# Scatters, a Wo load and Wq splits at other places of their queues, and the turn of the scaled queries in the middle of the output products of the block in front

## The chip, the cores and the metric

The program runs on one core of one Trainium2 chip. The metric is device time in microseconds (us) of one execution; lower is better. Engines: PE (TensorE, matrix products and transposes), DVE (VectorE), ACT (ScalarE), POOL (GpSimd) and SP (SyncE, which issues most DMAs). Each engine works through its own list of instructions in order; engines wait for each other by semaphores.

## What is computed

A transformer block in fp32 on x of 4 x 1024 tokens of width 512: linear attention with 16 query heads and 4 key heads, then 32 routed experts and a shared one. Cut to what matters:

```python
sq, sk = elu(q) + 1, elu(k) + 1              # q = ln(x) @ Wq.T + bq, 16 heads of 128
kv   = einsum('bhsd,bhse->bhde', sk, v)      # one 128x128 state for each key head
norm = einsum('bhsd,bhd->bhs', sq, sk.sum(2))
attn = einsum('bhsd,bhde->bhse', sq, kv) / (norm[..., None] + EPS)
x = x + layernorm(attn.reshape(b, s, H * D) @ Wo.T)
x = x + layernorm(experts(layernorm(x)) + shared(layernorm(x)))   # top 4 of 32, at most 256 tokens each
```

The attention's products with the state and with Wo are taken together: for each head the kernel makes kv times Wo once, a matrix M, and then output = (scaled sq) times M.

## The kernel before

fp32 products are done as three products of split operands (high part, rest): high*high, low*high, high*low. The helper `three` (L64 to L68) issues them, so most product rows have the lines L66, L67 and L68. A split takes two engines: ACT copies the high part, then DVE or POOL subtracts it from the source to give the low part.

The attention (`phase_attention`) walks over chunks c of 512 tokens (eight of them, and two steps more to drain), in each over 4 groups g of heads, in each over 4 tiles t. One such step is a **slot**, numbered s = 16c + 4g + t, and n = 4c + g. Every engine has a function `slot(c, g, t)` that writes its share of the step in a fixed order, by hand; there is no scheduler.

- **PE** (`slot` at L1171): the query product of s (one bias product at L1075, then 12 products with Wq; its first row marks the slot's start in the trace), small products of the routing, `key_values` at t = 3, then the output product of block s - 2 (`output`, 12 products, a_out_ps), then `turn_query(s - 1)`, four transposes (L1094) that turn the scaled queries into a_tr_ps, then the products of the next key tile. In even chunks (`makes(n)`) the slot also makes the group's M: parts 0 at t = 0, 1 and 2 at t = 1, 3 at the head of t = 2 (`make`, a_ka_ps or a_kb_ps).
- **ACT** (`slot` at L619): exp and relu of the query product (`queries`, L566 and L568), the high part of Wq (`wq_high`, L536, chunk 0 only), the issue of a load of raw Wo (`load_wo`, L541, which waits until POOL has split an earlier one), the high part of M (`state_high`, L561), of Wo (`wo_high`, L548) and of the turned queries (`queries_high`, L573).
- **DVE** (`slot` at L962): `queries` (L733) finishes elu + 1, `normal` (L743 four times, L748, L750, L752) works out the norm and scales the queries, `state_low` (L728) and `queries_low` (L758) are the low parts of M and of the turned queries, L820 the statistics of a layernorm, L671 to L681 those of the next key tile.
- **POOL** (`slot` at L462): `wo_low` (L430) and `wq_low` (L423) the low parts of Wo and Wq, `residual` (L437), `keys_low` (L418), a power for layernorms (L413, L468, L472), and the scatters of tokens to the experts' slots (L445), 16 for each chunk, dealt out over slots by the table SCATTERS: at (group, tile) it issues the scatters from the first number up to the second.

The output of block s - 2 reads the turned queries of s - 2 (a_st, both parts), the turn of s - 1 reads the queries that DVE's `normal` scaled in the slot before.

Of the kernel before, what the change touches and what calls it, by code (L numbers as in the profile page):

```python
# [35 lines left out]
HPG = H // G  # L36
# [43 lines left out]
SCATTERS = {(0, 1): (0, 4), (0, 2): (4, 8), (0, 3): (8, 12), (1, 0): (12, 16)}  # L80
# [3 lines left out]
def phase_attention(nc, d, x1, x2, slots, kept):  # L84
# [4 lines left out]
    with ExitStack() as ctx:  # L89
# [111 lines left out]
        def live(s):  # L201
            return 0 <= s < LIVE
# [10 lines left out]
        def makes(n):  # L213
            return n < NCH * G and (n // G) % 2 == 0

        def made(n):
            return 4 * (n // (2 * G)) + n % G
# [186 lines left out]
        def _(pool):  # L404
# [57 lines left out]
            def slot(c, g, t):  # L462
                n, m = c * G + g, key_tile(c, g)
# [15 lines left out]
                if t >= 1 and makes(n):  # L479
                    wo_low(made(n) * HPG + t + 2)  # L480
                if n < G - 1 and t >= 1:
                    for i in ([KC * (n + 1) + t - 1] if t < 3 else [KC * (n + 1) + 2, KC * (n + 1) + 3]):
                        wq_low(i)
                if m is not None and t == 1 and m + 1 < NT:
                    reciprocal_deviation(m + 1)
# [11 lines left out]
        def _(act):  # L497
# [121 lines left out]
            def slot(c, g, t):  # L619
# [8 lines left out]
                if n < G - 1 and t >= 1:  # L628
                    for i in ([KC * (n + 1) + t - 1] if t < 3 else [KC * (n + 1) + 2, KC * (n + 1) + 3]):
                        wq_high(i)  # L630
                if makes(n):
                    load_wo(made(n) * HPG + t + 3)
                if t == 1 and makes(n):
                    state_high(n, 1, ka_ps)
                    wo_high(made(n) * HPG + 3)
# [4 lines left out]
                if e1 is not None and (g, t) == (2, 2):  # L640
                    keep_turned_norm(e1, 2, kb_ps)
                if m is not None and t == 2:
                    keys_high(m)
# [12 lines left out]
                if live(s - 1):  # L656
                    queries_high(s - 1)
# [10 lines left out]
        def _(dve):  # L668
# [293 lines left out]
            def slot(c, g, t):  # L962
# [41 lines left out]
                if m is not None and t == 3:  # L1004
                    state(m)
                if live(s):
                    normal(s)
# [4 lines left out]
                if live(s - 1):  # L1012
                    queries_low(s - 1)
# [9 lines left out]
        def _(pe):  # L1023
# [73 lines left out]
            def output(s):  # L1097
# [7 lines left out]
                for i, j in enumerate((3, 0, 1, 2) if t == TPC - 1 else (0, 1, 2, 3)):  # L1105
# [8 lines left out]
                    if t == TPC - 1 and i == 0:  # L1114
                        last.then_inc(t_ms, 1)
                last.then_inc(t_out, 1)
# [54 lines left out]
            def slot(c, g, t):  # L1171
# [57 lines left out]
                if live(s - 1):  # L1229
                    turn_query(s - 1)  # L1230
# [679 lines left out]
```

## Time and profile before

| what | value |
|---|---|
| time, three runs | 1973.97, 1970.99, 1969.49 us (median 1970.99) |
| profiled execution, its own time | 1974.54 us |
| its span, first to last instruction | 1972.7 us |
| mean granted clock of PE | 0.946 |
| PE busy | 1773.3 us (90% of the span) |
| DVE busy | 1310.9 us (66%) |
| POOL busy | 682.0 us (35%) |
| ACT busy | 679.9 us (34%) |

The attention's slots run from 99.5 us to the end of the drain at about 1.3 ms; the experts and the shared expert follow. The 2 us between time and span lie around the span. A row of a timeline gives start, duration, engine, line, operation, output and inputs, and in brackets how long the engine sat idle before it and what ended that wait; an x2 row groups two instructions. The clock is a share of full speed: 1.0 is 2.4 GHz, half is 1.2 GHz.

### The profile page before, as it was taken

How to read it: one execution, taken by the hardware profiler on the slowest of the kernel's cores; microseconds unless marked ns; L12 is line 12 of the kernel's file. 1: busy time of each engine (PE TensorE's matmuls, PEld its weight loads, DVE VectorE, ACT ScalarE, POOL GpSimd, SP SyncE). 2: the span in 40 equal slices, each digit the busy share in tenths (PEclk: the TensorE clock that was granted, in tenths of full speed). 3: DMA queues.
4: the chain of work that ended last, by engine and by line, in shares of the span. 5: the costliest groups of instructions: out<-in, count | busy, mean ns of one | idle time of the engine just before them, and what ended most of it. 6: DMA issues, size and time to landing. Idle time of an engine off the chain costs nothing. (4 is left out here: it accounts for less than half of the span.)

```text
span 1972.7 us, 27604 instructions
## 1 busy us (share of the span) xinstructions
PE 1773.3 (90%) x8625; PEld 1466.3 (74%) x8625; DVE 1310.9 (66%) x3348; ACT 679.9 (34%) x1192; POOL 682.0 (35%) x553
## 2 busy tenths in 40 slices
PE   7889999999999999999998999722999969999997
PEld 5667778877878877878876777622899858888885
DVE  5556657587677587678577576532788846666667
ACT  3334332233332232332233322201555544333331
POOL 2222211034114025115015131034777734444543
PEclk9989999999999999999998999955999989999998
DMA  5348785455565445456445465113999861222222
GB/s 190 134 148 296 287 342 175 160 205 200 182 218 198 166 158 198 178 213 205 153 160 188 181 222 182 44 55 121 302 320 319 271 231 48 91 85 81 68 63 91
DMA packets 137908, 351.71 MB, mean 178 GB/s; under 512 B 26438, under 2 KB 37574, under 8 KB 126280
## 3 DMA queue, kind: packets, MB, share of 16 engines
q1 hardware_dynamic: 99688, 305.40, 44.2%
q10 hardware_dynamic: 17632, 33.04, 4.7%
q0 software_dynamic: 20480, 11.94, 2.1%
q8 instruction: 55, 0.90, 0.2%
q14 instruction: 53, 0.43, 0.1%
HBM read 254.51 MB, written 150.99 MB: 206 GB/s over the span
## 5 line engine op out<-in xcount | busy, mean ns | idle before, releaser
L733 DVE SCALAR_TENSOR_TENSOR a_sq<-a_q_exp,a_sq 128x512 f32<-128x512 f32 x128 | 101.6, 794 | 195.6 <-ACT a_sq L568 195.6
L66 PE MATMUL a_q_ps<-a_wq,a_xq 128*128 128x512 f32 x512 | 204.0, 398 | 19.3 <-POOL a_wq L423 9.8
L66 PE MATMUL a_out_ps<-a_mo,a_st 128*128 128x512 f32 x512 | 212.8, 416 | 7.2 <-DVE a_st L758 7.2
L67 PE MATMUL a_out_ps<-a_mo,a_st 128*128 128x512 f32 x512 | 207.3, 405 | 0.0
L68 PE MATMUL a_out_ps<-a_mo,a_st 128*128 128x512 f32 x512 | 207.2, 405 | 0.0
L67 PE MATMUL a_q_ps<-a_wq,a_xq 128*128 128x512 f32 x512 | 202.8, 396 | 0.0
L68 PE MATMUL a_q_ps<-a_wq,a_xq 128*128 128x512 f32 x512 | 202.4, 395 | 0.0
L430 POOL TENSOR_TENSOR a_wo<-a_raw,a_wo 128x512 fp32r<-128x512 f32 x64 | 82.8, 1294 | 326.1 <-ACT a_wo L548 326.0
L1597 POOL DMA_INDIRECT s_got<-expert_rows,s_slot x128 | 148.2, 1158 | 114.1 <-DVE s_slot L1765 59.4
L566 ACT ACTIVATE a_q_exp<-a_q_ps 128x512 f32<-128x512 f32 x128 | 76.5, 598 | 294.5 <-PE a_q_ps L68 294.5
L445 POOL DMA_INDIRECT slot_rows<-a_x_norm,a_slot_of x112 | 117.1, 1045 | 141.7 <-DVE a_xt_norm L942 110.8
L743 DVE SCALAR_TENSOR_TENSOR a_q_exp<-a_sq,a_ksum 128x128 f32<-128x128 f32 x512 | 149.8, 348 | 2.4
L758 DVE TENSOR_TENSOR a_st<-a_tr_ps,a_st 128x512 fp32r<-128x512 f32 x128 | 87.9, 687 | 81.4 <-ACT a_st L573 81.4
L413 POOL TENSOR_TENSOR a_rstd<-a_mv,a_power 128x1 f32<-128x1 f32 x32 | 17.6, 551 | 341.4 <-DVE a_mv L676 338.6
L66 PEld LDWEIGHTS a_q_ps<-a_wq,a_xq 128*128 128x128 f32 x512 | 98.1, 192 | 41.6 <-POOL a_wq L423 12.4
L573 ACT ACTIVATE a_st<-a_tr_ps 128x512 fp32r<-128x512 f32 x128 | 76.1, 595 | 140.9 <-PE a_tr_ps L1094 140.9
L66 PEld LDWEIGHTS a_out_ps<-a_mo,a_st 128*128 128x128 f32 x512 | 100.3, 196 | 31.6 <-DVE a_st L758 10.5
L66 PE MATMUL s_up_ps<-s_xt_h,s_up_h 128*128 (+1 forms) x256 | 101.2, 395 | 19.4 <-DVE s_xt_l L1677 14.6
L68 PEld LDWEIGHTS a_out_ps<-a_mo,a_st 128*128 128x128 f32 x512 | 99.4, 194 | 24.3
L67 PEld LDWEIGHTS a_out_ps<-a_mo,a_st 128*128 128x128 f32 x512 | 100.1, 196 | 21.4
L68 PEld LDWEIGHTS a_q_ps<-a_wq,a_xq 128*128 128x128 f32 x512 | 97.8, 191 | 21.5
L67 PEld LDWEIGHTS a_q_ps<-a_wq,a_xq 128*128 128x128 f32 x512 | 97.7, 191 | 21.5
(248 smaller groups left out, 4638.6 us busy)
## 6 DMA issues: line engine op xcount, KB each, us to landing
a_wq<-wq_split SPq DMA_DIRECT2D x56, 1024.0 KB, 5.1
kv_wo_split<-a_mo SPq DMA_DIRECT2D x16, 1536.0 KB, 6.4
a_mo<-kv_wo_split SPq DMA_DIRECT2D x16, 1536.0 KB, 8.0
x_turned_split<-a_xt SPq DMA_DIRECT2D x32, 512.0 KB, 2.9
a_xq<-x_turned_split SPq DMA_DIRECT2D x32, 512.0 KB, 5.2
slot_rows<-a_x_res SPq DMA_DIRECT2D x8, 2048.0 KB, 14.6
e_x_in<-slot_rows SPq DMA_DIRECT2D x32, 512.0 KB, 5.6
e_up<-in_up SPq DMA_DIRECT2D x32, 512.0 KB, 5.6
```

The lines of the kernel that those rows point to most:

```text
L66: pe.matmul(out, lhs[0], rhs[0], start=first, stop=False, skip_group_check=True)
L67: pe.matmul(out, lhs[0], rhs[1], start=False, stop=False, skip_group_check=True)
L68: return pe.matmul(out, lhs[1], rhs[0], start=False, stop=last, skip_group_check=True)
L413: pool.tensor_tensor(rstd[:, :], mv[:, 1:2], power[:, 0:1], ALU.pow).then_inc(p_rstd, 1)
L430: pool.tensor_tensor(wo[:, k % 2, 1, :], raw[:, k % 2, :], wo[:, k % 2, 0, :].bitcast(F32), ALU.subtract).then_inc(p_wo, 1)
L445: pool.indirect_dma_start(slots, bass.IndirectOffsetOnAxis(ap=slot_of[:, t, k:k + 1], axis=0), norm_rows(e)[:, t, :], None, bounds_check=N ...
L566: act.activation(q_exp[:, :], q_ps[:, :], ACT.Exp).then_inc(a_q, 1)
L573: act.activation(st[:, s % 2, 0, :], tr_ps[:, :], ACT.Copy).then_inc(a_th, 1)
L733: dve.scalar_tensor_tensor(out=sq[:, s % 2, :], in0=q_exp[:, :], scalar=1.0, in1=sq[:, s % 2, :], op0=ALU.min, op1=ALU.add).then_inc(d_sq, 1)
L743: last = dve.scalar_tensor_tensor(out=q_exp[:, at], in0=sq[:, s % 2, at], scalar=1.0, in1=ksum[:, b % 2, g * D:(g + 1) * D], op0=ALU.mult, ...
L758: dve.tensor_tensor(st[:, s % 2, 1, :], tr_ps[:, :], st[:, s % 2, 0, :].bitcast(F32), ALU.subtract).then_inc(d_tl, 1)
L1597: pool.indirect_dma_start(got[:, r, k, :], None, rows, bass.IndirectOffsetOnAxis(ap=slot[:, t, k:k + 1], axis=0), bounds_check=NSLOT - 1, ...
```

## The change

Four moves. SCATTERS gives five scatters to (0, 2) in place of four, four to (0, 3), none to (1, 0), and the last three to (1, 1). On POOL, the Wq splits of a slot go ahead of its second Wo split. On ACT, at t = 1 the high part of M's part 1 goes ahead of the Wo load, and `queries_high(s - 1)` goes ahead of the key tile's and M's other copies; on DVE, `queries_low(s - 1)` goes ahead of `normal(s)`. On PE, `turn_query(s - 1)` is issued after the sixth of the twelve products of `output(s - 2)` and no longer at the end of the slot (the very first one excepted, which has no output product in front). No instruction is added or taken away, and no data moves elsewhere.

```diff
-SCATTERS = {(0, 1): (0, 4), (0, 2): (4, 8), (0, 3): (8, 12), (1, 0): (12, 16)}
+SCATTERS = {(0, 1): (0, 4), (0, 2): (4, 9), (0, 3): (9, 13), (1, 1): (13, 16)}
...
-                if t >= 1 and makes(n):
-                    wo_low(made(n) * HPG + t + 2)
                 if n < G - 1 and t >= 1:
                     for i in ([KC * (n + 1) + t - 1] if t < 3 else [KC * (n + 1) + 2, KC * (n + 1) + 3]):
                         wq_low(i)
+                if t >= 1 and makes(n):
+                    wo_low(made(n) * HPG + t + 2)
...
+                if t == 1 and makes(n):
+                    state_high(n, 1, ka_ps)
                 if makes(n):
                     load_wo(made(n) * HPG + t + 3)
                 if t == 1 and makes(n):
-                    state_high(n, 1, ka_ps)
                     wo_high(made(n) * HPG + 3)
...
+                if live(s - 1):
+                    queries_high(s - 1)
                 if m is not None and t == 2:
                     keys_high(m)
...
-                if live(s - 1):
-                    queries_high(s - 1)
...
+                if live(s - 1):
+                    queries_low(s - 1)
                 if live(s):
                     normal(s)
...
-                if live(s - 1):
-                    queries_low(s - 1)
...
+                    if i == 1 and live(s + 1):
+                        turn_query(s + 1)
                 last.then_inc(t_out, 1)
...
-                if live(s - 1):
+                if live(s - 1) and not live(s - 2):
                     turn_query(s - 1)
```

Three places show how the instructions stand.

POOL in chunk 0, from the second slot of group 0 on (L423 splits Wq, L430 splits Wo, L418 is the keys' low part), first before, then now:

```order
L423 TENSOR_TENSOR a_wq<-a_raw,a_wq 128x512
L413 TENSOR_TENSOR a_rstd<-a_mv,a_power 128x1
L418 TENSOR_TENSOR a_sk_l<-a_sk,a_sk_h 128x512
L430 TENSOR_TENSOR a_wo<-a_raw,a_wo 128x512
L423 TENSOR_TENSOR a_wq<-a_raw,a_wq 128x512
L430 TENSOR_TENSOR a_wo<-a_raw,a_wo 128x512
L423 TENSOR_TENSOR a_wq<-a_raw,a_wq 128x512 x2
```

```order
L423 TENSOR_TENSOR a_wq<-a_raw,a_wq 128x512
L430 TENSOR_TENSOR a_wo<-a_raw,a_wo 128x512
L413 TENSOR_TENSOR a_rstd<-a_mv,a_power 128x1
L418 TENSOR_TENSOR a_sk_l<-a_sk,a_sk_h 128x512
L423 TENSOR_TENSOR a_wq<-a_raw,a_wq 128x512
L430 TENSOR_TENSOR a_wo<-a_raw,a_wo 128x512
L423 TENSOR_TENSOR a_wq<-a_raw,a_wq 128x512 x2
L430 TENSOR_TENSOR a_wo<-a_raw,a_wo 128x512 x2
```

In every slot the Wq split stands in front of the Wo split that it stood behind; the pair of Wq splits at t = 3 likewise.

POOL in chunk 2, from the last slot of group 0 into the third of group 1 (L445 a scatter, L437 the residual), before and now:

```order
L430 TENSOR_TENSOR a_wo<-a_raw,a_wo 128x512
L445 DMA slot_rows<-a_x_norm,a_slot_of 8192x512 x4
L437 TENSOR_TENSOR a_acc<-a_acc,a_x_res 128x512 x2
L445 DMA slot_rows<-a_x_norm,a_slot_of 8192x512 x4
L430 TENSOR_TENSOR a_wo<-a_raw,a_wo 128x512
L437 TENSOR_TENSOR a_acc<-a_acc,a_x_res 128x512 x2
L430 TENSOR_TENSOR a_wo<-a_raw,a_wo 128x512
L413 TENSOR_TENSOR a_rstd<-a_mv,a_power 128x1
```

```order
L430 TENSOR_TENSOR a_wo<-a_raw,a_wo 128x512
L445 DMA slot_rows<-a_x_norm,a_slot_of 8192x512 x4
L437 TENSOR_TENSOR a_acc<-a_acc,a_x_res 128x512 x2
L430 TENSOR_TENSOR a_wo<-a_raw,a_wo 128x512
L437 TENSOR_TENSOR a_acc<-a_acc,a_x_res 128x512 x2
L430 TENSOR_TENSOR a_wo<-a_raw,a_wo 128x512
L413 TENSOR_TENSOR a_rstd<-a_mv,a_power 128x1
L445 DMA slot_rows<-a_x_norm,a_slot_of 8192x512 x3
```

The four scatters between the two residuals are gone; three stand behind all else that POOL does in the slot, one has gone to group 0.

ACT in the second slot of group 1 of chunk 2 (L541 the Wo load, L561 the high part of M, L573 that of the turned queries), before and now:

```order
L566 ACTIVATE a_q_exp<-a_q_ps 128x512
L568 ACTIVATE a_sq<-a_q_ps 128x512
L541 DMA a_raw<-in_wo 128x512
L561 ACTIVATE a_mo<-a_ka_ps 128x512
L548 ACTIVATE a_wo<-a_raw 128x512
L561 ACTIVATE a_mo<-a_ka_ps 128x512
L573 ACTIVATE a_st<-a_tr_ps 128x512
```

```order
L566 ACTIVATE a_q_exp<-a_q_ps 128x512
L568 ACTIVATE a_sq<-a_q_ps 128x512
L561 ACTIVATE a_mo<-a_ka_ps 128x512
L541 DMA a_raw<-in_wo 128x512
L548 ACTIVATE a_wo<-a_raw 128x512
L573 ACTIVATE a_st<-a_tr_ps 128x512
L561 ACTIVATE a_mo<-a_ka_ps 128x512
```

The copy of M's part 1 no longer stands behind the load, and the turned queries' copy stands ahead of that of part 2.

DVE in the second slot of group 1 of chunk 7 (L758, now L759, is the low part of the turned queries; the L743 rows to L752, now L744 to L753, are `normal`), before and now:

```order
L820 BN_STATS a_stats<-a_acc 128x6 x2
L733 SCALAR_TENSOR_TENSOR a_sq<-a_q_exp,a_sq 128x512
L743 SCALAR_TENSOR_TENSOR a_q_exp,a_norm<-a_sq,a_ksum 128x128 x4
L748 TENSOR_SCALAR a_norm<-a_norm 128x4
L750 RECIPROCAL a_rn<-a_norm 128x4
L752 TENSOR_TENSOR a_sq<-a_sq,a_rn 128x512
L758 TENSOR_TENSOR a_st<-a_tr_ps,a_st 128x512
```

```order
L821 BN_STATS a_stats<-a_acc 128x6 x2
L734 SCALAR_TENSOR_TENSOR a_sq<-a_q_exp,a_sq 128x512
L759 TENSOR_TENSOR a_st<-a_tr_ps,a_st 128x512
L744 SCALAR_TENSOR_TENSOR a_q_exp,a_norm<-a_sq,a_ksum 128x128 x4
L749 TENSOR_SCALAR a_norm<-a_norm 128x4
L751 RECIPROCAL a_rn<-a_norm 128x4
L753 TENSOR_TENSOR a_sq<-a_sq,a_rn 128x512
```

The low part moved from behind the scaling of the next queries to in front of it.

## Rows read from the trace of the kernel before

**Rows 1.** Waits of PE: who for whom, us in total, times, longest.

```profile
PE a_ka_ps L66 <- DVE a_mo L728: 33.7, 13, 5.7
...
PE a_q_ps L66 <- POOL a_wq L423: 9.8, 5, 3.9
PE a_q_ps L66 <- DMA a_wq<-wq_split: 9.4, 4, 3.7
...
PE a_out_ps L66 <- DVE a_st L758: 7.2, 7, 1.7
```

**Rows 2.** Timeline of PE, line L1075: the first product of slots 4, 5, 36, 37, 38, 41, 42.

```profile
137.20 0.48 PE L1075 MATMUL a_q_ps<-a_brow,a_pick 128*128 128x512 f32 x1
149.42 0.48 PE L1075 MATMUL a_q_ps<-a_brow,a_pick 128*128 128x512 f32 x1
...
441.42 0.48 PE L1075 MATMUL a_q_ps<-a_brow,a_pick 128*128 128x512 f32 x1
448.76 0.48 PE L1075 MATMUL a_q_ps<-a_brow,a_pick 128*128 128x512 f32 x1
466.78 0.39 PE L1075 MATMUL a_q_ps<-a_brow,a_pick 128*128 128x512 f32 x1
...
491.69 0.48 PE L1075 MATMUL a_q_ps<-a_brow,a_pick 128*128 128x512 f32 x1
503.09 0.39 PE L1075 MATMUL a_q_ps<-a_brow,a_pick 128*128 128x512 f32 x1
```

**Rows 3.** Timelines of POOL, ACT and PE around slot 4.

```profile
132.42 1.28 POOL L423 TENSOR_TENSOR a_wq<-a_raw,a_wq 128x512 fp32r<-128x512 f32 x1
139.11 1.26 POOL L430 TENSOR_TENSOR a_wo<-a_raw,a_wo 128x512 fp32r<-128x512 f32 x1 [5.41 <-ACT a_wo L548]
140.32 2.54 POOL L423 TENSOR_TENSOR a_wq<-a_raw,a_wq 128x512 fp32r<-128x512 f32 x2
...
137.39 0.63 ACT L536 ACTIVATE a_wq<-a_raw 128x512 fp32r<-128x512 f32 x1 [2.88 <-DMA a_raw<-in_wq]
...
141.64 0.50 PE L66 MATMUL a_q_ps<-a_wq,a_xq 128*128 128x512 f32 x1 [2.60 <-POOL a_wq L423]
...
142.92 0.80 PE L66 MATMUL a_q_ps<-a_wq,a_xq 128*128 128x512 f32 x1 [0.31 <-POOL a_wq L423]
```

**Rows 4.** Busy time by window: PE, PEld, DVE, ACT, POOL, then PEclk, DMA share, GB/s.

```profile
224.00:264.00 40.00, 37.33 (x170) 30.19 (x170) 22.63 (x66) 14.44 (x27) 8.66 (x8) 0.96 0.99 376
```

**Rows 5.** Timelines of POOL, ACT, DVE and PE in slot 37; last row PE in slot 101.

```profile
449.69 2.55 POOL L437 TENSOR_TENSOR a_acc<-a_acc,a_x_res 128x512 f32<-128x512 f32 x2
...
457.25 1.30 POOL L430 TENSOR_TENSOR a_wo<-a_raw,a_wo 128x512 fp32r<-128x512 f32 x1
458.47 2.51 POOL L437 TENSOR_TENSOR a_acc<-a_acc,a_x_res 128x512 f32<-128x512 f32 x2
460.93 1.29 POOL L430 TENSOR_TENSOR a_wo<-a_raw,a_wo 128x512 fp32r<-128x512 f32 x1
...
459.02 0.60 ACT L561 ACTIVATE a_mo<-a_ka_ps 128x512 fp32r<-128x512 f32 x1 [5.89 <-POOL a_wo L430]
...
460.25 2.12 DVE L743 SCALAR_TENSOR_TENSOR a_q_exp<-a_sq,a_ksum 128x128 f32<-128x128 f32 x1
...
460.39 0.80 PE L66 MATMUL a_ka_ps<-a_wo,a_kv_h 128*128 128x512 f32 x1 [4.91 <-DVE a_mo L728]
...
1068.20 0.79 PE L66 MATMUL a_ka_ps<-a_wo,a_kv_h 128*128 128x512 f32 x1 [1.92 <-DVE a_mo L728]
```

**Rows 6.** Timeline of PE at the end of slot 45.

```profile
543.62 0.49 PE L66 MATMUL a_ka_ps<-a_wo,a_kv_h 128*128 128x512 f32 x1 [1.18 <-DVE a_mo L728]
```

**Rows 7.** Timelines of DVE (its share of slot 116) and PE (seventh output product, slot 117).

```profile
1187.26 0.69 DVE L752 TENSOR_TENSOR a_sq<-a_sq,a_rn 128x512 f32<-128x512 f32 x1
1187.87 0.69 DVE L758 TENSOR_TENSOR a_st<-a_tr_ps,a_st 128x512 fp32r<-128x512 f32 x1
...
1190.11 0.40 PE L66 MATMUL a_out_ps<-a_mo,a_st 128*128 128x512 f32 x1
```

## Prediction

> **What bounds the kernel now.** I read the page's busy table first: PE is busy for 90% of the span, so only time in which PE stands, or runs at the half clock after standing, can be won. Then PE's waits [rows 1], of which four groups touch what the change moves: PE waits 33.7 us in 13 places for the low part of M, 9.8 us in 5 for POOL's split of Wq, 9.4 us in 4 for loads of Wq, and 7.2 us in 7 for the low part of the turned queries. Then the timeline around the largest of them, slot by slot, to see which engine ended last. A wait costs more than its own length, since PE comes back at 1.2 GHz: slot 4 lasts from 137.20 to 149.42, 12.22 us, of which 2.91 are waits [rows 2, 3], while slot 36 of the same kind lasts 7.34 [rows 2].
>
> **Term A, Wq splits ahead of Wo splits (chunk 0).** PE needs parts 6 and 7 of Wq at 139.04 (141.64 less 2.60) and stands until POOL has split them [rows 3]. POOL does the two from 140.32 on, 2.54 us, behind a Wo split at 139.11 that had waited 5.41 for ACT's copy of Wo. ACT had copied the last Wq part at 137.39 + 0.63 = 138.02, and that copy had itself waited 2.88 for a raw load [rows 3]. In the new order the pair starts at about 138.0 and not 140.32 at the latest. It starts earlier still, since the split at 132.42 moves up in front of its Wo split to about 127, and the raw buffer that it frees is loaded again by so much earlier. Part 6 can then be ready before 139.0 and part 7 within a few tenths of its turn. The Wo split that now stands behind the pair comes up to 2.5 later, and PE needs it a slot later; SP's stores of the split Wq go out earlier with it. The slot's excess is 12.22 - 7.34 = 4.88: 2.91 of waits and 2.0 of half clock. The group has 9.8 us of waits in three such slots, with 2.0 behind each about 15.8. That is the upper end. The lower is 0, by the DMA: PE that comes earlier meets the same loads earlier. From 224 to 264 us the DMA engines are 0.99 busy at 376 GB/s [rows 4], and PE waits 9.4 us for loads of Wq already [rows 1]. Only the last of the three slots lies near that stretch, so I take back 2 and set **A = 13.9**.
>
> **Term B, scatters and the copy of M at group 1, t = 1 (chunks 2, 4, 6).** Slot 37 lasts 18.02, slot 41 of the same kind 11.40 [rows 2]: 6.62 too much. PE waits 4.91 for M's part 1 at 460.39 [rows 5]. Backwards: DVE's low part waited for ACT's copy at 459.02, which had waited 5.89 behind the Wo load, which waits for the Wo split of 457.25, which stood behind four scatters (from the residual's end, 452.24, to 457.25: 5.0 us). Both links go. The scatters leave this place, and the copy leaves its place behind the load, so it follows the making of part 1. PE does that ahead of the twelve output products, which end at 455.48 (460.39 - 4.91), so about 3 us before; copy and low part take 0.6 and 0.7, and are there some 1 us before PE wants them. What is late next is M's part 3 at the head of the next slot: POOL now runs split, residual, split from 452.3 to 457.4 without a gap. DVE's first L743 at 460.25 took 2.12, past the end of the residual, and came free only when the Wo split of 460.93 ended at 462.22 [rows 5]. If so again, DVE scales the queries from 457.4 on and makes the low part of part 2 behind that (2.1 + 0.7, at 460.2), and PE wants it 16 products after 455.48, at 0.25 each (slot 41 has 44 and a turn in 11.40): at 459.5, a wait of 0.7. The Wo load itself goes out 0.6 later on ACT's queue; the split that it feeds is needed a group later. The gain is 6.6 - 0.7 = 5.9 in each of slots 37 and 69. In slot 101 no key products lie between parts 2 and 3, so PE runs into DVE's queue: part 3 came at 1068.20 [rows 5] and comes earlier by the scatters' 5.0, less 0.69 for the low part of the turned queries that now goes first, less 0.9 that POOL stands for ACT: 3.4. **B = 5.9 + 5.9 + 3.4 = 15.2**. Ends: 22.5 if nothing is late next (6.6 + 6.6 + the longest wait 5.7 [rows 1] + the 1.92 of part 3 [rows 5] + 1.7 of half clock), and 0 if that block of POOL's holds DVE ahead of part 1 too.
>
> The Trainium skill, SBUF — State Buffer, "Who interferes with whom", says that a DVE instruction with two inputs in SBUF contends with a POOL instruction that reads SBUF, and that the one that comes first has the port pair for its whole instruction. By that rule L743 would have got in between the residual and the split; the row shows it held through both. By the rule B would be some 2.7 larger.
>
> **Term C, the scatters' new places.** The fifth scatter at (0, 2), 1.3 us, falls into POOL's wait for the next Wo copy there, and the three at (1, 1) stand behind everything that POOL does in the slot: nothing on PE's path. Before the keys' low part of the next slot they may cost up to 1.
>
> **Term D, turned queries ahead of the scaling.** PE waits 7.2 us in 7 places for the low part of the turned queries [rows 1], because it stands behind the whole scaling of the next ones: L752 starts at 1187.26, L758 at 1187.87 [rows 7]. It now goes in front, some 2 us earlier, and the turn that it reads comes six products earlier. The longest of these waits is 1.7. **D = 6** of 7.2, ends 0 and 7.2.
>
> **Term E, what stands behind it.** M's low parts and the scaling come 0.69 (L758 [rows 7]) later wherever DVE is behind. PE waits for M's part 3 at the end of slot 45 for 1.18 [rows 6], and in four further even-chunk slots in the same way; each grows by 0.69: **E = -3.5**, ends 0 and -5.
>
> **Term F, the turn inside the output.** The same four transposes with the same two changes of operand: 0 on PE. They now wait for the scaled queries earlier by six products, 1.4 us. The tightest of 127 places is that of [rows 7]: the scaling ends at 1187.26 + 0.69 = 1187.95, the seventh product starts at 1190.11, 2.16 later. The scaling becomes later by 0.69, and by up to 1.4 where it now waits for the turn, the copy and the low part in front of it. 1.4 is under 2.16, so I price this at 0.
>
> **Sum.** 13.9 + 15.2 + 6 - 3.5 = 31.6. The profiled execution took 1974.5 us by itself, of which 1972.7 are the span, and becomes 1942.9; it lies 3.5 above the median of the runs, 1971.0. Of that median the sum gives 1939.4: I say 1940.
>
> **Rivals.**
> *The DMA takes A back.* Chunk 0 writes and reads the split Wq while PE runs ahead. For it speaks 0.99 of DMA [rows 4] and the 9.4 us of waits [rows 1]; against it, that slots 4 and 8 lie long before that stretch. Time: 1971.0 - 17.7 = 1953.
> *POOL's block holds DVE at group 1, t = 1*, so that M's part 1 is late again for another reason. For it speaks the 2.12 of L743 [rows 5]; against it, that the copy's end, 459.62, and PE's start at 460.39 leave 0.77 for the low part: POOL ran its residual then and did not hold it. Time: 1971.0 - 16.4 = 1955.
> *Both of these*: 1971.0 - 2.5 = 1968.5, the case next to no change: nothing of what is moved ends last.
> *Slower: the turn in mid-output waits for the scaled queries.* One loop now holds turn, ACT copy, low part, scaling, next turn; where POOL's residual or a Wo load holds DVE or ACT, the scaling comes late, and PE stands in the middle of the output and pays half clock behind it. It decides from a lateness of 2.16 us [rows 7]. Taking the distance from the scaling's end to the seventh product in all 127 places, a lateness of 4 us everywhere would cost 31 us in 32 of them and cancel the sum; one of 5 would cost 73, and give 1971.0 - 31.6 + 73 = 2012. For it: L743 held for 2.12 [rows 5]. Against it: that hold is there already today and is in the distance; what the change adds is 1.4.
> *The change doesn't do what it says*: the lists of instructions show each move in place, so I give this nothing.
>
> **How the numbers follow.** Forecast 0.66, DMA 0.14, POOL's block 0.08, both 0.04, slower 0.08. The range: lower end 15.8 + 22.5 + 7.2 = 45.5, so 1925; I take 1924. Upper end: A at 0 and E at -5, with B and D at 15.2 and 0, gives 10.2 and 1961; I take 1962. That holds the first three cases, 0.88, less their tails. About 0.2%, 4 us, is what a measurement of this kernel tells from no change. Faster by over that: 0.66 + 0.14 + 0.08 = 0.88; within it 0.04; slower 0.08.
>
> **What would show it.** In the profile after: PE's waits for POOL's Wq split near 0, and slot 4 at 7 to 8 us (A); slots 37 and 69 at about 12 us, without a wait for part 1 of M (B); no waits of output products for the low part of the turned queries (D); the wait at the end of slot 45 near 1.9 (E); no wait of L1095 for DVE (F). I am wrong if the transposes wait in many slots, if waits for loads of Wq grow by the 9.8 that went, or if slot 37 still shows 4 us of wait.

## The result, and the profile after

The changed kernel takes 1941.89 us, the median of four runs (1937.75 to 1944.25); the kernel before, timed beside it, 1970.24 (1966.93 to 1973.97). The ratio is 0.9853, with a 95% interval of 0.9828 to 0.9878. The forecast was 1940, with a range of 1924 to 1962, so the total came out near the forecast. One step of the sum did not: term B, the scatters and the copy at group 1, t = 1, gave less than half of its 15.2 us. Terms A and D and the waits for loads of Wq gave more than they were priced at, and E, C and F cost more.

The profiled execution of the changed kernel took 1937.75 us (span 1936.0), the fastest of its four; that of the kernel before took 1974.54, above all four of its runs. So the two traces lie 36.7 us apart in span, 8 more than the medians.

PE's waits in the changed kernel, against [rows 1]; its columns are the total, the times and the longest, in us:

```profile
PE a_ka_ps L66 <- DVE a_mo L729: 23.5, 11, 4.8
...
PE a_ka_ps L66 <- issue: 10.6, 3, 4.9
...
PE a_q_ps L66 <- DMA a_wq<-wq_split: 4.3, 2, 3.0
...
PE a_tr_ps L1095 <- DVE a_sq L753: 2.5, 4, 1.3
```

The waits for POOL's split of Wq and for the low part of the turned queries have left the list. The waits for loads of Wq have halved (5.6 in a second profile of this kernel, from 8.7 in a second one of the kernel before). The waits for M's low part went from 33.7 to 23.5, but a group "issue" of 10.6 in 3 (1.9 in 1 before) stands beside them, two of which are new waits in slots 37 and 69. The turn has waits of its own, 2.5 us in 4.

The first products of slots 4, 5, 37 and 38, from the timeline of PE in the changed kernel, against [rows 2]:

```profile
136.80 0.40 PE L1076 MATMUL a_q_ps<-a_brow,a_pick 128*128 128x512 f32 x1
144.06 0.48 PE L1076 MATMUL a_q_ps<-a_brow,a_pick 128*128 128x512 f32 x1
...
427.23 0.48 PE L1076 MATMUL a_q_ps<-a_brow,a_pick 128*128 128x512 f32 x1
444.30 0.39 PE L1076 MATMUL a_q_ps<-a_brow,a_pick 128*128 128x512 f32 x1
```

Slot 4 now lasts 7.26 us, the length of slot 36. Slot 37 lasts 17.07, where 12 was forecast and 18.01 was before.

POOL around slot 4 in the changed kernel, against [rows 3]:

```profile
134.12 2.54 POOL L423 TENSOR_TENSOR a_wq<-a_raw,a_wq 128x512 fp32r<-128x512 f32 x2 [2.19 <-ACT a_wq L536]
136.80 1.29 POOL L430 TENSOR_TENSOR a_wo<-a_raw,a_wo 128x512 fp32r<-128x512 f32 x1
```

The pair of Wq splits is over at 136.66, before the slot begins; before, it began at 140.32.

The lengths of some slots, each the distance from its first product to the next slot's, for every kernel that the next section tells of (us; "again" is a second profile of the same program):

| slot | before | again | changed | again | e1 | e2 | e3 | e4 | e5 | e6 | e9 | f1 | f2 | f4 |
|---|---|---|---|---|---|---|---|---|---|---|---|---|---|---|
| 4 | 12.22 | 12.22 | 7.26 | 7.27 | 7.32 | 7.34 | 12.18 | 12.30 | 12.25 | 7.27 | 7.74 | 7.27 | 7.27 | 7.27 |
| 16 | 11.20 | 10.98 | 8.16 | 8.21 | 8.34 | 8.28 | 9.12 | 9.22 | 9.22 | 8.09 | 7.86 | 8.27 | 11.26 | 8.30 |
| 37 | 18.01 | 18.08 | 17.07 | 17.97 | 18.18 | 11.84 | 16.33 | 16.46 | 11.84 | 14.94 | 11.84 | 11.42 | 11.42 | 11.42 |
| 45 | 12.83 | 12.82 | 13.41 | 13.41 | 12.82 | 12.82 | 13.41 | 12.83 | 12.82 | 13.21 | 12.83 | 13.41 | 11.42 | 13.41 |
| 53 | 9.31 | 9.30 | 10.82 | 10.98 | 9.31 | 12.47 | 9.36 | 9.31 | 12.47 | 10.41 | 12.49 | 9.36 | 9.36 | 9.36 |
| 69 | 19.35 | 17.94 | 17.86 | 18.39 | 18.02 | 11.46 | 16.32 | 14.89 | 11.84 | 16.50 | 11.81 | 11.42 | 11.42 | 11.42 |
| 76 | 14.03 | 10.90 | 10.90 | 10.90 | 10.90 | 12.44 | 12.47 | 10.90 | 12.44 | 10.90 | 12.46 | 10.90 | 10.90 | 12.46 |
| 80 | 9.62 | 11.25 | 7.03 | 10.67 | 11.28 | 9.56 | 8.97 | 11.04 | 9.69 | 10.77 | 9.50 | 7.46 | 12.21 | 9.07 |
| 101 | 18.21 | 18.50 | 14.21 | 14.26 | 18.49 | 14.60 | 18.05 | 15.94 | 14.77 | 12.93 | 13.34 | 12.69 | 10.57 | 12.05 |
| 119 | 6.65 | 6.65 | 6.58 | 6.58 | 6.65 | 6.65 | 6.58 | 6.65 | 6.65 | 6.58 | 6.58 | 10.15 | 9.74 | 6.58 |

What became late in slot 37, from the timelines of POOL, DVE and PE in the changed kernel, against [rows 5]:

```profile
427.17 0.97 POOL L445 DMA_INDIRECT slot_rows<-a_x_norm,a_slot_of  x1 [0.30 <-issue]
428.16 2.55 POOL L437 TENSOR_TENSOR a_acc<-a_acc,a_x_res 128x512 f32<-128x512 f32 x2
430.65 1.27 POOL L430 TENSOR_TENSOR a_wo<-a_raw,a_wo 128x512 fp32r<-128x512 f32 x1
432.23 3.04 POOL L437 TENSOR_TENSOR a_acc<-a_acc,a_x_res 128x512 f32<-128x512 f32 x2 [0.30 <-DMA a_x_res<-in_x]
...
427.54 4.42 DVE L749 TENSOR_SCALAR a_norm<-a_norm 128x4 f32<-128x4 f32 x1
...
433.42 0.68 DVE L687 TENSOR_TENSOR a_xt<-a_ka_ps,a_xt 128x512 fp32r<-128x512 f32 x1
...
434.31 0.47 PE L66 MATMUL a_ka_ps<-a_wo,a_kv_h 128*128 128x512 f32 x1 [3.84 <-issue]
```

Read it from below. PE waits 3.84 us ahead of the making of M's part 1, which writes a_ka_ps. The list calls this "issue"; the code has PE wait there for the low part of the key tile (L687), which reads the same a_ka_ps and ends at 434.10, 0.21 before PE starts. L687 stands in DVE's queue behind the scaling of block 36, and of that scaling L749, an addition to 128 x 4 numbers (0.17 us in most rows), took 4.42: it began while a scatter ran and ended at 431.96, when residual and Wo split had all gone by without a gap (431.92). So the wait that the change was to remove, ahead of part 2 for the low part of part 1, is gone (part 2 starts at 439.89 without a wait), and a new one stands in front of the twelve output products ahead of it. Slot 69 shows the same, 4.86. In the kernel before, the scaling of block 36 was over at 448.83, 0.86 ahead of the residual at 449.69 [rows 5]. From the timeline of DVE before:

```profile
448.14 0.69 DVE L752 TENSOR_TENSOR a_sq<-a_sq,a_rn 128x512 f32<-128x512 f32 x1
```

### The profile page after: what moved, and what is told of

Read it like the earlier page. It is cut to its first block and busy times, and to the rows that moved or that the text cites. A ratio compares the mean times of both kernels' runs of the same rounds, so it can differ in the third digit from the quotient of the medians.

```text
span 1936.0 us, 27604 instructions
## 1 busy us (share of the span) xinstructions
PE 1756.6 (91%) x8625; PEld 1453.3 (75%) x8625; DVE 1302.7 (67%) x3348; ACT 690.0 (36%) x1192; POOL 686.7 (35%) x553
## 5 line engine op out<-in xcount | busy, mean ns | idle before, releaser
L734 DVE SCALAR_TENSOR_TENSOR a_sq<-a_q_exp,a_sq 128x512 f32<-128x512 f32 x128 | 92.6, 724 | 166.6 <-ACT a_sq L568 165.9
L430 POOL TENSOR_TENSOR a_wo<-a_raw,a_wo 128x512 fp32r<-128x512 f32 x64 | 83.1, 1299 | 278.3 <-ACT a_wo L548 277.9
L445 POOL DMA_INDIRECT slot_rows<-a_x_norm,a_slot_of x112 | 118.6, 1059 | 137.8 <-DVE a_xt_norm L943 106.9
L744 DVE SCALAR_TENSOR_TENSOR a_q_exp<-a_sq,a_ksum 128x128 f32<-128x128 f32 x512 | 163.5, 373 | 0.0
L759 DVE TENSOR_TENSOR a_st<-a_tr_ps,a_st 128x512 fp32r<-128x512 f32 x128 | 88.1, 688 | 102.3 <-ACT a_st L573 102.2
L413 POOL TENSOR_TENSOR a_rstd<-a_mv,a_power 128x1 f32<-128x1 f32 x32 | 17.7, 552 | 339.9 <-DVE a_mv L677 337.0
L573 ACT ACTIVATE a_st<-a_tr_ps 128x512 fp32r<-128x512 f32 x128 | 76.6, 599 | 136.2 <-PE a_tr_ps L1095 135.4
L68 PEld LDWEIGHTS a_out_ps<-a_mo,a_st 128*128 128x128 f32 x512 | 97.0, 190 | 23.8
L68 PEld LDWEIGHTS a_q_ps<-a_wq,a_xq 128*128 128x128 f32 x512 | 98.0, 191 | 21.6
L67 PEld LDWEIGHTS a_out_ps<-a_mo,a_st 128*128 128x128 f32 x512 | 97.8, 191 | 15.0
L66 PEld LDWEIGHTS a_out_ps<-a_mo,a_st 128*128 128x128 f32 x512 | 97.8, 191 | 15.0 <-DVE a_st L759 0.5
```

What stands on the lines that cost most here:

```text
L66: pe.matmul(out, lhs[0], rhs[0], start=first, stop=False, skip_group_check=True)
L67: pe.matmul(out, lhs[0], rhs[1], start=False, stop=False, skip_group_check=True)
L68: return pe.matmul(out, lhs[1], rhs[0], start=False, stop=last, skip_group_check=True)
L413: pool.tensor_tensor(rstd[:, :], mv[:, 1:2], power[:, 0:1], ALU.pow).then_inc(p_rstd, 1)
L430: pool.tensor_tensor(wo[:, k % 2, 1, :], raw[:, k % 2, :], wo[:, k % 2, 0, :].bitcast(F32), ALU.subtract).then_inc(p_wo, 1)
L445: pool.indirect_dma_start(slots, bass.IndirectOffsetOnAxis(ap=slot_of[:, t, k:k + 1], axis=0), norm_rows(e)[:, t, :], None, bounds_check=N ...
```

## The experiments

Two theories stood against each other for slots 37 and 69. Theory 1: the scaling of block 36 has become late, because the turned queries go ahead of it, and therefore meets POOL's block. The rival: POOL's block, closed up by taking the scatters out, holds DVE there in any case. The other runs take the terms of the sum apart.

**Only the Wq splits (e1).** The kernel before with one edit:

```diff
+                if n < G - 1 and t >= 1:
+                    ... wq_low(i)
                 if t >= 1 and makes(n):
                     wo_low(made(n) * HPG + t + 2)
-                if n < G - 1 and t >= 1:
-                    ... wq_low(i)
```

> The kernel before with the Wq splits ahead of the Wo splits on POOL, nothing else. Theory 1 (POOL's order alone made the waits of slots 4, 8, 12, and the loads of chunk 1 only gain by it): the three slots fall to 7.3 us, 16 us in all, slot 16 loses another 1.5 to 3 of its wait for a load, and the rest stays: 17 to 19 us off, about 1952. Rival (the DMA takes it back): slot 16's wait for a load of Wq grows from 2.71 to 5 or more, and the whole is worth 10 or less, 1960 or above.

1952.78 us against 1969.81, ratio 0.992 (0.9891 to 0.9949). Slots 4, 8 and 12 last 7.3 us, 15.8 off together, and slot 16 lost 2.86, 1.31 of it waiting (1.5 to 3 was expected). The rest of the 2.86 is clock, 0.85 to 1.00, and not clearly this edit's: in e3, e4 and e5, which leave the Wq splits in place, slot 16 runs at 1.00 too and lasts 9.1 to 9.2. The waits of slots 48 and 80 for loads stay (3.64 and 2.32, before 3.66 and 2.22). Theory 1 holds in the main: PE coming earlier did not wait longer for loads. The take-back of 2 in the forecast had the wrong sign.

**Everything but the turn (e2).** The changed kernel, with the diff towards it:

```diff
-                    if i == 1 and live(s + 1):
-                        turn_query(s + 1)
...
-                if live(s - 1) and not live(s - 2):
+                if live(s - 1):
                     turn_query(s - 1)
```

and `queries_high` and `queries_low` at their old places behind the other copies and the scaling.

> The changed kernel with the turn at the end of the slot and the turned queries' copies at their old places: scatters, Wo load and Wq splits stay moved. Theory 1 (in the changed kernel DVE's scaling of block 36 starts later, because the turned queries go first, and so runs into POOL's block of residual and split; without the turn it is done before): slots 37 and 69 last 12 to 13.5 us with no wait for part 1 of M, slot 101 about 14; 19 from the Wq splits and 13 to 15 from here, about 1937. Rival (POOL's block holds DVE there whatever the turn does): slots 37 and 69 last 17 us or more, about 1949. In both the slots at the head of group 3 in odd chunks keep their 11.8 us, if the turn's place was what changed the clock there.

1943.87 us, ratio 0.9867 (0.9833 to 0.9902). Slots 37, 69 and 101 last 11.84, 11.46 and 14.60: 17.7 below the first profile of the kernel before and 16.6 below the second, a little more than theory 1 and term B of the forecast (15.2) had counted. DVE and POOL in that run, from the timelines:

```profile
430.41 0.17 DVE L749 TENSOR_SCALAR a_norm<-a_norm 128x4 f32<-128x4 f32 x1
...
430.82 0.69 DVE L753 TENSOR_TENSOR a_sq<-a_sq,a_rn 128x512 f32<-128x512 f32 x1
...
432.37 2.56 POOL L437 TENSOR_TENSOR a_acc<-a_acc,a_x_res 128x512 f32<-128x512 f32 x2
...
442.66 0.49 PE L66 MATMUL a_ka_ps<-a_wo,a_kv_h 128*128 128x512 f32 x1 [0.16 <-DVE a_mo L729]
```

The scaling is over at 431.51, 0.86 before the residual begins, and part 3 of M waits 0.16 (0.7 was forecast). The total missed the expected 1937 by 7 us, some 5 of it for a reason neither theory held: slots 53 and 85, at the same place of odd chunks, became 3.16 and 2.01 longer. There an output product waits for the low part of the turned queries, 2.90 in slot 53:

```profile
590.47 0.50 PE L66 MATMUL a_out_ps<-a_mo,a_st 128*128 128x512 f32 x1 [2.90 <-DVE a_st L759]
```

In the changed kernel this wait is gone, since the turned queries go ahead of the scaling; instead the turn waits 1.27 for the scaled queries. So the new table has a price in odd chunks that term C did not have. The slots at the head of group 3 did not all keep their 11.8: 28, 60 and 92 lasted 13.34, 10.20 and 11.75 (on such steps see the second profiles below).

**Only the turn (e3).** The kernel before with `turn_query` in the output and both copies ahead; scatters, Wo load and Wq splits as before.

```diff
+                    if i == 1 and live(s + 1):
+                        turn_query(s + 1)
```

> The kernel before with the turn inside the output products and the turned queries' copies ahead, nothing else. Theory 1 (the turn wins some 3 us of waits of output products and 1.6 us of half clock at each of slots 28, 60, 92, and gives back 3 to 4 in waits for M's part 3 and 2.5 in its own waits for the scaled queries): about 4 us off, 1966, between 1962 and 1971; slots 37 and 69 keep their waits of about 5. Rival (all that the change won beyond 19 and 6.4 is the turn's, and more): 12 us off, 1958.

1960.3 us, ratio 0.9954 (0.9936 to 0.9973): 9.5 off, between theory and rival, so the total tells neither. By slots: the waits of the output products are gone, the waits for part 3 grew by 0.4 to 1.2, and slots 37 and 69 last 16.3. Their waits are 2.7 and 4.1, not the 5 expected. With the scatters in their old places, the scaling of block 36 is held as well (L743, 3.23 us, in slot 37), but the slots are shorter than before all the same.

**Only the copy ahead of the Wo load (e4), only the table of scatters (e5).** Which of the two links of term B holds?

```diff
-SCATTERS = {(0, 1): (0, 4), (0, 2): (4, 8), (0, 3): (8, 12), (1, 0): (12, 16)}
+SCATTERS = {(0, 1): (0, 4), (0, 2): (4, 9), (0, 3): (9, 13), (1, 1): (13, 16)}
```

(that is e5; e4 has the two moved lines of `state_high(n, 1, ka_ps)` alone)

> The kernel before with the copy of M's part 1 ahead of the Wo load on ACT, nothing else. Theory 1 (the scatters are the link that holds: part 2 of M needs the Wo split of 457.25, which stays behind them, so PE waits for that split in place of the low part): slots 37 and 69 go from 18.0 and 19.4 to 16 to 17, slot 101 likewise by 1.5; 4 to 6 off, 1965. Rival (the copy's place behind the load is the link): slots 37 and 69 at 12 to 13, 1956.

> The kernel before with the new table of scatters, nothing else. Theory 1 (the scatters are the link that holds): the Wo split comes 4 to 5 us earlier, the load behind it goes out in time, and slots 37 and 69 last 11.4 to 12.5, with slots 53 and 85 some 2 to 3 longer as in the run without the turn: 10 to 14 off, about 1958. Rival (both links are needed): slots 37 and 69 stay at 15 or more, 1965.

e4: 1962.41 us, ratio 0.9951 (0.9932 to 0.997). Slots 37, 69 and 101 last 16.46, 14.89 and 15.94, with waits of 3.23, 3.24 and 4.18 for the Wo split, which stays behind the scatters. Slot 37, from the timelines of POOL and PE (the split ends at 459.27):

```profile
457.99 1.28 POOL L430 TENSOR_TENSOR a_wo<-a_raw,a_wo 128x512 fp32r<-128x512 f32 x1
...
459.37 0.47 PE L66 MATMUL a_ka_ps<-a_wo,a_kv_h 128*128 128x512 f32 x1 [3.23 <-issue]
```

e5: 1965.09, ratio 0.9975 (0.9955 to 0.9995). Slots 37 and 69 last 11.84 with no wait at all. So the scatters were the link: alone, the copy's move gives part of it, and once they are gone it adds 0.4 us at most (e2 against e5). e5's total missed the expected 1958: slots 53 and 85 gave 5.2 back as in e2, and slots 28, 33 and 44 were 1.6 longer each in this profile with equal waits (on 28 and 44 see below; slot 33 ran at a mean clock of 0.89, in the kernel before at 1.00, with the same wait of 2.01).

**Without the addition of 1e-6 (e6).** Is it L749 itself that is held?

```diff
-                dve.tensor_scalar(norm[:, :], norm[:, :], NORM_EPS, None, ALU.add).then_inc(d_rn, 1)
```

> The changed kernel without L749, the addition of 1e-6 to the norms (left out; the norms are so large that it is below their last bit), so that the reciprocal reads the sums. Theory 1 (L749 is the one instruction that POOL's row of scatter, residual and split held for 4.42 us in blocks 36 and 68): it is gone, the reciprocal and the scaling slip in before the residual, and slots 37 and 69 fall from 17.1 and 17.9 to 12 to 13.5; other held L749 go too: 8 to 14 us below the changed kernel, about 1930. Rival (whatever DVE does next is held in its place): slots 37 and 69 stay at 16 or more, 1938 to 1942.

1935.78 us, ratio 0.9816 (0.9781 to 0.985). Theory 1 of this run fell: the next instruction is held in its place. From the timelines of DVE and POOL:

```profile
429.46 4.93 DVE L751 TENSOR_TENSOR a_sq<-a_sq,a_rn 128x512 f32<-128x512 f32 x1
...
429.08 0.98 POOL L445 DMA_INDIRECT slot_rows<-a_x_norm,a_slot_of  x1 [0.30 <-issue]
430.06 2.56 POOL L437 TENSOR_TENSOR a_acc<-a_acc,a_x_res 128x512 f32<-128x512 f32 x2
432.56 1.27 POOL L430 TENSOR_TENSOR a_wo<-a_raw,a_wo 128x512 fp32r<-128x512 f32 x1
433.96 2.81 POOL L437 TENSOR_TENSOR a_acc<-a_acc,a_x_res 128x512 f32<-128x512 f32 x2
```

Here it is the scaling itself, 0.69 long in most rows, that starts in the scatter and comes out at 434.39, after the gap at 433.83 to 433.96. Slots 37 and 69 still last 14.94 and 16.50, and the total is 6 below the changed kernel's. Slot 37 and the total lie between what theory 1 and the rival said; it is the row of L751 that decides.

**The low part of the turned queries back behind the scaling (e9).** The changed kernel with the turn in the output and

```diff
-                if live(s - 1):
-                    queries_low(s - 1)
                 if live(s):
                     normal(s)
...
+                if live(s - 1):
+                    queries_low(s - 1)
```

> The changed kernel with the low part of the turned queries back behind the scaling on DVE; the turn stays inside the output. Theory 1 (the hold in slot 37 comes of the scaling waiting for the turn's low part, which stands in front of it): the scaling of block 36 is done before POOL's residual begins, slots 37 and 69 last 12 to 13.5 us, the waits for M's part 3 fall back by 0.5 to 0.7 each, and output products wait for the low part of the turned queries again, 3 to 7 us in all: 8 to 14 below the changed kernel, 1928 to 1934. Rival (the turn's place itself delays the scaling): slots 37 and 69 stay at 16 or more, 1939 to 1945.

Slots 37 and 69 last 11.84 and 11.81 without a wait: it is the low part in front of the scaling that makes it late, not the turn's place. From the timelines of DVE and POOL in that run:

```profile
427.80 0.29 DVE L744 SCALAR_TENSOR_TENSOR a_q_exp<-a_sq,a_ksum 128x128 f32<-128x128 f32 x1
...
429.19 0.69 DVE L753 TENSOR_TENSOR a_sq<-a_sq,a_rn 128x512 f32<-128x512 f32 x1
...
430.74 2.55 POOL L437 TENSOR_TENSOR a_acc<-a_acc,a_x_res 128x512 f32<-128x512 f32 x2
```

The scaling's first instruction starts 2.24 us ahead of slot 37 (427.80 against 430.04), in the changed kernel 0.69 ahead (426.54 against 427.23), and POOL's residual comes 0.70 behind the slot's start here (430.74) and 0.93 there (428.16). The 2.1 us of scaling fit in front of that in the one, and not in the other.

The total, expected at 1928 to 1934, was 1949.09 (1939.57 to 1950.92; ratio 0.9889, 0.9861 to 0.9916). What slots 37 and 69 won, the outputs lost: waits for the low part of the turned queries came back, 13.5 us in 10 places (slot 53 2.87, slot 85 2.81, slot 117 3.29), nearly twice the 7 expected at most, and the waits of PE from slot 0 to the start of slot 127 add up to 40.7, in the changed kernel to 40.6. The profiled execution took 1939.6, near the changed kernel's; why the other runs of this kernel are up to 11 us longer, no profile here shows.

**POOL waits for DVE (f1).** If a hold of 4.4 comes of starting 1.4 too early, POOL should start later:

```diff
-                if e1 is not None and (g, t) in ((1, 0), (1, 1)):
-                    residual(e1, (2 * t, 2 * t + 1))
+                if e1 is not None and (g, t) == (1, 0):
+                    if live(s):
+                        pool.wait_ge(d_sqn, s + 1)
+                    residual(e1, (0, 1))
...
                     wo_low(made(n) * HPG + t + 2)
+                if e1 is not None and (g, t) == (1, 1):
+                    if live(s):
+                        pool.wait_ge(d_sqn, s + 1)
+                    residual(e1, (2, 3))
```

> The changed kernel in which POOL's residual waits until DVE has scaled the queries of the slot (both places, group 1, t = 0 and 1), and the second residual stands behind the Wo split. Theory 1 (POOL's elementwise work, once begun, holds DVE's for as long as it runs without a gap, so it is cheaper that POOL waits 0.6 than that DVE waits 4.4): no DVE instruction over 2 us in slots 36, 37, 68, 69; slots 37 and 69 last 11.4 to 13 us, and slots 53 and 85 lose their waits; 11 to 15 below the changed kernel, about 1929. Rival (the hold only moves to the next instruction or the late residual makes statistics late): 1938 or above.

1930.15 us (1928.05 to 1930.87), ratio 0.9784 (0.9756 to 0.9811), 12 below the changed kernel. POOL in slot 37, from its timeline:

```profile
430.08 2.55 POOL L437 TENSOR_TENSOR a_acc<-a_acc,a_x_res 128x512 f32<-128x512 f32 x2 [0.58 <-DVE a_sq L759]
432.59 1.29 POOL L430 TENSOR_TENSOR a_wo<-a_raw,a_wo 128x512 fp32r<-128x512 f32 x1
435.06 1.29 POOL L430 TENSOR_TENSOR a_wo<-a_raw,a_wo 128x512 fp32r<-128x512 f32 x1 [1.18 <-ACT a_wo L554]
438.37 2.56 POOL L437 TENSOR_TENSOR a_acc<-a_acc,a_x_res 128x512 f32<-128x512 f32 x2 [2.02 <-DVE a_sq L759]
```

POOL stands 0.58 and 2.02 us, off PE's path, and slots 37 and 69 last 11.42 each, the length of slot 41 [rows 2]: no part of M is waited for. The edit also moves the second residual behind the Wo split. That is not what freed block 36: in the changed kernel its scaling came free at 431.96, ahead of the second residual at 432.23. Slots 53 and 85 are at 9.36. One new wait came, in the last chunk: PE waits 3.36 in slot 119 for normed rows that DVE may not write before the late scatters have landed.

**The same with no such wait in the last chunk (f4).**

```diff
-                    if live(s):
+                    if live(s) and c < NCH - 1:
                         pool.wait_ge(d_sqn, s + 1)
```

> The run in which POOL's residual waits for the scaling, with that wait left out in the last chunk, where slots are shortest. Theory 1 (there the wait makes the three scatters late, whose landing DVE awaits before it writes the next normed rows): slots 119 and 120 fall from 10.15 and 8.32 to 6.6 and 7.1, slots 37, 69 stay at 11.4; about 4 below that run, 1926. Rival (the second residual's place behind the split does it): slot 119 stays at 9 or more, 1930.

1927.99 us (1923.27 to 1936.23), ratio 0.9776 (0.9749 to 0.9803). Slot 119 is back at 6.58 and slot 120 at 6.98, by the mechanism expected; the total is not told apart from f1's.

**Part 2's low part ahead of the scaling (f2).** f1 with, on DVE at t = 1,

```diff
+                if t == 1 and makes(n):
+                    state_low(n, 2, ka_ps)
                 if live(s):
                     normal(s)
```

> The run before (POOL's residual waits for the scaling), and on DVE at t = 1 the low part of M's part 2 ahead of the scaling and not behind it. Theory 1 (PE's waits for part 3 of M are waits for DVE's order: the scaling's 2.1 us and the turned queries' 0.7 stand in front of a low part whose input is there): the waits of slots 45, 77, 97, 101, 105, 109 at part 3 fall by 1.2 to 2 each, 8 to 12 us in all, about 1920. Rival (the low part then waits for its copy and the scaling comes late for the turn): waits of the turn for the scaled queries of over 1 us appear behind slots with t = 1, 1928 or above.

1936.98 us (1933.27 to 1942.2), ratio 0.9817 (0.9795 to 0.984): no faster than f1, by the medians 7 us slower, though the two intervals overlap a little. The waits that it aimed at fell as theory 1 said, 8.5 us in all (slot 45 from 1.77 to none, slot 109 from 4.79 to 2.81), and the turn did not wait, so the rival's mechanism is out too. The gain went into loads of Wq, for which PE waits 10.6 us instead of 2.1, in slots 16, 48 and 80, and into a wait of 3.38 in slot 103 of the same kind as f1's in slot 119:

```profile
542.69 0.79 PE L66 MATMUL a_q_ps<-a_wq,a_xq 128*128 128x512 f32 x1 [4.26 <-DMA a_wq<-wq_split]
```

Why these loads land later there was not settled.

**Second profiles of both kernels.**

> The kernel before, unchanged, for a second profile. Theory 1 (the steps of 1.6 us at slots with the routing's thin products are the clock's and differ between executions of one program): some of slots 28, 44, 60, 76, 92, 108, 124 differ by about 1.6 from the first profile, with equal waits. Rival (they belong to the order of instructions): all within 0.2.

> The changed kernel, unchanged, for a second profile. The same as for the kernel before: by theory 1 some of these slots differ by about 1.6 from its first profile, by the rival none.

1976.15 and 1944.66 us. With equal waits, slots 60, 76, 92, 108 and 124 of the kernel before differ by -1.58, -3.12, +1.57, +1.54 and +3.14 between its two profiles; slots 60, 78 and 108 of the changed kernel by +1.58, -1.61 and +1.57. So these steps belong to the execution and not to the order of instructions, and those that the experiments showed at such slots (28, 44, 60, 76, 92, 108, 124) are not laid to their edits; at 28 and 44 themselves the second profiles agree with the first, so there it is argued from the likeness. All but slot 78 are slots in which 32 thin products of the routing go ahead of the output. Steps of this size occur elsewhere too: between the two profiles of the kernel before, slots 48 and 69 differ by 1.58 and 1.41 with waits equal within 0.1. The busy time of slot 76 by window, first in the first profile, then in the second (columns: PE, PEld, DVE, ACT, POOL, then PEclk, DMA share, GB/s):

```profile
826.25:840.28 14.03, 14.03 (x72) 12.19 (x70) 4.90 (x15) 3.41 (x8) 1.28 (x1) 0.76 0.53 182
```

```profile
819.79:830.70 10.91, 10.91 (x72) 9.67 (x70) 4.89 (x15) 3.41 (x8) 1.28 (x1) 1.00 0.65 234
```

The same 72 products, PE busy throughout in both, at a mean granted clock of 0.76 and of 1.00.

## Why the prediction was right in its total, step by step

Slot sums below are of the first two profiles; where the second pair differs, it stands in brackets.

- **A, forecast 13.9.** Slots 4, 8 and 12 gave 16.0, the upper end, and e1 shows the one edit that did it: alone it is worth 17.0 by the medians. The 2 that the DMA was to take back came the other way, in slot 16, whose wait for a load fell by 1.4 (1.2) and whose length by 3.0 (2.8). Mis-sized by 3 to 5, the right mechanism with a wrong sign in its correction. Slots 48 and 80 lost 4.5 more (1.5). That is not A's, as their waits for loads are unchanged in e1; with the turn alone (e3) they are 0.6 shorter each, and the rest is partly clock.
- **B, forecast 15.2: the step that failed.** Slots 37, 69 and 101 gave 6.4 (3.9). Slot 101 gave its part, 4.0 (4.2) for 3.4; slots 37 and 69 gave 2.4 (-0.3) for 11.8. The prediction's own sign of being wrong, 4 us of wait in slot 37, is there: 3.84 (4.76). The forecast's chain for the scatters was sound, and e2 and e5 show it: without the turn's moves slots 37 and 69 are free but for a wait of 0.16. What failed is that the moves were priced one by one. The sentence "The scaling becomes later by 0.69, and by up to 1.4" was written for term F, where it was compared with the distance to the turn. The measured lateness, 1.55 (2.24 to 0.69 ahead of the slot), is near it. But it was not compared with the 0.86 by which that scaling was over before POOL's residual, and that was the closer limit. The rival "POOL's block holds DVE at group 1, t = 1" had this outcome for slots 37 and 69, with a chance of 0.08; it placed the hold an instruction too late, in slot 37's own scaling and not in that of block 36. What it had against itself was that POOL's residual did not hold the low part of M (L728). That instruction reads one of its inputs from PSUM (a_ka_ps), and in all 14 profiles no row of its kind is longer than 0.69 us; it says nothing of the scaling.
- **C, forecast 0, up to 1.** Alone, the new table cost 5.2 in slots 53 and 85 (e5); together with the turn, 1.5 in slot 53 (1.7, and 1.5 in slot 85), shared with F.
- **D, forecast 6.** All seven waits went. Slots 111, 112, 117, 118 and 126 lost 4.0, and from slot 127's start to the end of the last output product the time fell from 21.6 to 16.5, 5.1 (5.4). That is 9.1 for 7.2 of waits. In slot 127 the mean clock rose from 0.84 to 1.00, the half clock behind a wait that term A had counted and term D had not; the other five ran at 1.00 before as well.
- **E, forecast -3.5.** Slots 45, 77, 97, 105 and 109 grew by 3.4 (3.8). Part 3 in slot 45, from the timeline, against [rows 6]:

```profile
521.78 0.50 PE L66 MATMUL a_ka_ps<-a_wo,a_kv_h 128*128 128x512 f32 x1 [1.77 <-DVE a_mo L729]
```

  Slots 98, 102 and 110, each right behind such a wait, grew by another 3.1 (2.2) without a wait of their own, slot 110 at a clock of 0.72 where it had 0.87. Such steps also occur between two profiles of one program (slot 98: 7.29 and 6.13 in the kernel before), so not all of this need be E's.
- **F, forecast 0.** The turn waits 2.5 us in 4 places (3.9 in 5), 1.27 of it in slot 53, where POOL held DVE's L734 for 3.50. The slower rival needed a lateness of 4 us everywhere to cancel the sum; the turn waits in 4 of its 127 places.

What A, D and the loads of slots 48 and 80 gave over their prices, 12.7 (9.8), covers what B, E, C and F fell short, 13.3 (17.0), nearly in the first pair and a good half of it in the second. So the total stood by luck as much as by its reasoning. The turn's moves are nearly free of net worth here: with them 1941.89, without them (e2) 1943.87, inside what a measurement of this kernel can tell.

## What to carry to other kernels

An edit that makes one engine's work later by a microsecond has to be compared with every limit that this engine meets afterwards, not only with the consumer that one has in mind; here the nearest limit was another engine's elementwise block. When GpSimd and VectorE both work elementwise on SBUF, it can pay to decide by a semaphore which goes first: in slot 37, 0.58 and 2.02 us of GpSimd standing took away 3.84 us of TensorE standing. Several moves that are each sound should be timed singly as well as together: the table of scatters alone freed slots 37 and 69, and a second move of the same change closed them again.

## What the runs showed of the hardware

A DVE instruction can be held through several POOL instructions: 4.42 us (scatter, two residuals, Wo split) and 4.93 us (the same row). In other rows of the same runs it is let in between two: in e2 two L744 in a row took 1.36 and 1.37, one POOL instruction each. Both long ones began in the last 0.6 us of a scatter with elementwise work right behind it, and the rows of the 14 profiles show that such a start goes with the hold. Take the scatters behind which a residual or a Wo split starts within 0.06 us. Seven DVE instructions meet them again and again: the four of elu and scaling (L734, L744, L749, L753 in the changed kernel) and those that write a_kv_h, a_kv_l and a_acc. All 80 of their rows that begin in the scatter's last 0.65 us are held to the end of POOL's unbroken row of one to three instructions, and end 0.04 to 0.56 behind it. None of the 53 that begin earlier in the scatter is held. In the changed kernel L749 began 0.61 before the scatter's end. The low parts of M, of the turned queries and of the key tile, which read one input from PSUM, are never longer than 0.69 in 3136 rows.

The Trainium skill, SBUF — State Buffer, "Who interferes with whom", has whichever of the two comes first keep the shared ports for its whole instruction, and counts `tensor_scalar` among the operations that can contend for them. The 4.42 us of L749, a TENSOR_SCALAR on 128 x 4, agree with the second; as to the first, it was held through three elementwise instructions and not one.

The same program at the same place ran at a mean granted clock of 0.76 in one execution and 1.00 in the next, in slots where thin products of 32 columns go ahead of full ones, with 1.5 to 1.6 or 3.1 us of difference each time. What decides it was not found. A difference of 1.6 us in such a slot is no evidence for an edit, and a comparison of two traces needs a second profile of at least one of them.
